# Leaky softmax of a fused graph network: a relu, an add with row minimum and one exponential in place of two exponentials and their maximum

**Trace summary.** The page is one execution under the profiler, slowest core; times in us unless marked ns, Lnnn a source line. Parts: engine busy times, 40 slices in busy tenths (PEclk is TensorE's granted clock), DMA queues, the critical chain, the costliest instruction groups (busy, mean ns, idle before and its releaser), DMA issues.

```text
span 2784.2 us, 53435 instructions
## 1 busy us (share of the span) xinstructions
PE 2669.2 (96%) x16771; PEld 2393.3 (86%) x16868; DVE 2296.3 (82%) x8507; ACT 2147.7 (77%) x3982; POOL 1690.8 (61%) x2197
## 2 busy tenths in 40 slices
PE   3699999999999999999999999999999999999997
PEld 2588888888888989898988898989888998998997
DVE  6998988888888888888888888888988777777774
ACT  4688888878787878787878788877878777776774
POOL 5556666556766655665676665565766645544655
PEclk7699999999999999999999999999999999999999
DMA  5221322122322121212221212221223111111121
GB/s 177 89 69 54 103 81 85 62 82 66 103 81 77 56 80 45 80 65 92 79 96 53 80 65 77 65 71 57 91 81 99 54 52 52 35 52 52 50 64 53
DMA packets 118590, 203.44 MB, mean 73 GB/s; under 512 B 12800, under 2 KB 85536, under 8 KB 118304
## 3 DMA queue, kind: packets, MB, share of 16 engines
q1 hardware_dynamic: 118304, 199.97, 22.0%
HBM read 116.05 MB, written 83.89 MB: 72 GB/s over the span
## 4 chain that ended last, share of the span: by engine, by line
PE 69%; DVE 14%; POOL 7%; issue 6%; ACT 3%; DMA 0%; DVEq 0%; SPq 0%; POOLq 0%; ACTq 0%
PE bank L603 32%; PE bank L586 26%; PE ps_u L562 5%; DVE st L944 3%; DVE g_lo L970 3%; POOL xo L372 3%; PE ps_u L644 2%; POOL rs L1258 2%; PE ps_s L557 2%; DVE ub L1025 2%; POOL hb L372 1%; DVE ub L1055 1%; PE ps_s L549 1%; DVE ub L939 1%; ACT g_hi L835 1%
## 5 line engine op out<-in xcount | busy, mean ns | idle before, releaser
L603 PE MATMUL bank<-w_hi,g_hi 128*128 128x256 f32 x3072 | 894.1, 291 | 18.7 <-DVE g_lo L970 18.0
L603 PE MATMUL bank<-w_hi,g_lo 128*128 128x256 f32 x3072 | 867.7, 282 | 0.0
L603 PE MATMUL bank<-w_lo,g_hi 128*128 128x256 f32 x3072 | 866.3, 282 | 0.0
L835 ACT ACTIVATE g_hi<-bank,b_eff 128x512 fp32r<-128x512 f32 x768 | 529.1, 689 | 431.9 <-PE bank L586 426.5
L970 DVE TENSOR_TENSOR g_lo<-bank,g_hi 128x512 fp32r<-128x512 f32 x768 | 517.0, 686 | 178.3 <-ACT bank L837 165.2
L586 PE MATMUL bank<-zt_hi,w_hi 128*128 128x512 f32 x1536 | 646.7, 421 | 9.5 <-DVE g_lo L970 4.1
L603 PEld LDWEIGHTS bank<-w_hi,g_hi 128*128 128x128 f32 x3072 | 581.3, 189 | 30.5 <-DVE g_lo L970 29.3
L586 PE MATMUL bank<-zt_hi,w_lo 128*128 128x512 f32 x1536 | 607.2, 395 | 0.0
L586 PE MATMUL bank<-zt_lo,w_hi 128*128 128x512 f32 x1536 | 606.4, 395 | 0.0
L603 PEld LDWEIGHTS bank<-w_lo,g_hi 128*128 128x128 f32 x3072 | 581.7, 189 | 0.8
L603 PEld LDWEIGHTS bank<-w_hi,g_lo 128*128 128x128 f32 x3072 | 581.1, 189 | 0.0
(11 more groups left out here) (98 smaller groups left out, 4235.0 us busy)
## 6 DMA issues: line engine op xcount, KB each, us to landing
xb<-x_scratch SPq DMA_DIRECT2D x88, 512.0 KB, 3.9
x_scratch<-xo SPq DMA_DIRECT2D x64, 512.0 KB, 4.6
xin<-in_x SPq DMA_DIRECT2D x38, 512.0 KB, 5.8
r_scratch<-elu_r SPq DMA_DIRECT2D x32, 512.0 KB, 3.0
xin<-r_scratch SPq DMA_DIRECT2D x32, 512.0 KB, 4.8
out<-xo SPq DMA_DIRECT2D x32, 512.0 KB, 3.2
m<-m_scratch SPq DMA_DIRECT2D x96, 128.0 KB, 3.9
x_scratch<-h SPq DMA_DIRECT2D x24, 512.0 KB, 2.9
```

What stands on the lines that cost most here:

```text
L603: mm = pe.matmul(y, g[:, c, r * P:(r + 1) * P], w[:, l, c, :], start=(c == 0 and n == 0), stop=(c == C - 1 and n == 2))
L835: act.activation(g_hi[:, c, :], block_in, ACT.Gelu, bias=bias).then_inc(g_hi_ready, 1)
```

**Starting point.**

| | before |
|---|---|
| time, median of 3 runs | 2784.17 us (2783.93 to 2784.34) |
| profiled execution, span | 2784.2 us |
| TensorE matmul busy | 2669.2 us (96%) |
| VectorE busy | 2296.3 us (82%) |
| ScalarE busy | 2147.7 us (77%) |
| GpSimd busy | 1690.8 us (61%) |
| chain that ended last | TensorE 69%, VectorE 14%, GpSimd 7%, issue 6%, ScalarE 3% |

**Computes.**

```python
# first attention, h = relu(layernorm(x))
scores = jax.nn.leaky_relu(f1[:, :, None] + f2[:, None, :], negative_slope=ALPHA)   # ALPHA = 0.2
scores = jnp.where(adj == 0, NEG_INF, scores)
attn = jax.nn.softmax(scores, axis=2)
h_prime = jnp.einsum('bnm,bmi->bni', attn, graph_input)
...
# three layers
for l in range(attn_w.shape[0]):
    si = x @ attn_w[l, :d]
    sj = x @ attn_w[l, d:]
    scores = si[:, :, None] + sj[:, None, :] + attn_b[l]
    scores = jnp.where(scores >= 0, scores, 0.2 * scores)
    scores = jnp.where(mask, scores, -jnp.inf)
    attn = jax.nn.softmax(scores, axis=-1)
    agg = jnp.einsum('bij,bjd->bid', attn, x)
    h = layernorm(x + agg, g1[l], beta1[l])
    ff = jax.nn.gelu(h @ W1[l] + b1[l], approximate=False) @ W2[l] + b2[l]
    x = layernorm(h + ff, g2[l], beta2[l])
```

**Patch.** For a score block s and a row term b the kernel now computes 0.2 (s + 4 relu(s + b)), which is the leaky relu less a constant of the row. ScalarE makes relu(4 s + 4 b); VectorE adds it to s, scales by -0.2 and takes the row minimum; ScalarE makes one exponential with its row sum; VectorE inverts the sum. The row terms, times 4, are made at the end of the step before. TensorE makes the scores of unit s + 2 ahead of the aggregate of unit s + 1 instead of after hidden chunk 1. The relu of the main layers stands after the first Gelu pair, that of the first attention after the high rows. The diff, cut to its core (the same renames stand in the fill steps and in the steps of the first chunk):

```diff
 EPS = 1e-5
 SLOPE = 0.2
+RISE = (1.0 - SLOPE) / SLOPE
+HUGE = 3.0e38
 BIG = 2.0 ** 100
...
                 hidden(0)
+                next_scores()
                 aggregates()
                 hidden(1)
-                next_scores()
                 first_turn()
...
-            def exps(e, scores, cols):
+            def above(e, scores, heads):
                 for t in range(T):
-                    src = scores[:, t * P:(t + 1) * P]
-                    act.activation(e[:, t, :], src, ACT.Exp, bias=cols[:, 0, t:t + 1])
-                    a = act.activation(src, src, ACT.Exp, bias=cols[:, 1, t:t + 1], scale=SLOPE)
+                    a = act.activation(e[:, t, :], scores[:, t * P:(t + 1) * P], ACT.Relu, bias=heads[:, t:t + 1],
+                                       scale=RISE)
+                return a
+            def exps(e, scores, lows, sums):
+                for t in range(T):
+                    a = act.activation(e[:, t, :], scores[:, t * P:(t + 1) * P], ACT.Exp, bias=lows[:, t:t + 1],
+                                       scale=-1.0, accum_out=sums[:, t:t + 1])
                 return a
...
+                def next_above():
+                    if live(s + 2):
+                        act.wait_ge(scores_ready, st.nth(s + 2))
+                        act.wait_ge(si_ready, st.nth(s + 2))
+                        above(e1, ps_s, si).then_inc(above_ready, 1)
+                def first_above():
+                    if v1 is not None:
+                        act.wait_ge(scores0_ready, st.nth0(v1))
+                        act.wait_ge(si0_ready, st.nth0(v1))
+                        above(e0, ps_s0, si0).then_inc(above0_ready, 1)
                 def next_exps():
                     if live(s + 2):
-                        act.wait_ge(cc_ready, st.nth(s + 2))
-                        exps(e1, ps_s, cc).then_inc(e12_ready, 1)
+                        act.wait_ge(low_ready, st.nth(s + 2))
+                        exps(e1, ps_s, low, rsum).then_inc(e_ready, 1)
                 def first_exps():
                     if v1 is not None:
-                        act.wait_ge(cc0_ready, st.nth0(v1))
+                        act.wait_ge(low0_ready, st.nth0(v1))
                         if v1:
                             act.wait_ge(et0_ps, st.nth0(v1 - 1))
-                        exps(e0, ps_s0, cc0).then_inc(e12_0_ready, 1)
+                        exps(e0, ps_s0, low0, rsum0).then_inc(e0_ready, 1)
...
                         act.wait_ge(g_hi_ready, st.nth(s, C, c + 1))
                         act.activation(block_in, block_in, ACT.Gelu, bias=bias).then_inc(gelu_done, 1)
+                        if c == 0:
+                            next_above()
                         if c == 1:
                             turned0()
-                        if c == 3:
-                            first_norm()
                 else:
                     turned0()
                 high_rows()
+                first_above()
                 if first_chunk:
                     make_rows()
                 next_exps()
...
-            def branch_biases(nth, u, scores, sm, dot, cols, per_head, steps_sem, ready):
-
-                dve.tensor_reduce(sm[:, 0, :], scores.rearrange("p (t m) -> p t m", t=T), AX, ALU.max)
-                if per_head is None:
-                    dve.tensor_copy(sm[:, 1, :], dot[:, 0, :]).then_inc(steps_sem, 1)
-                else:
-                    dve.tensor_scalar(sm[:, 1, :], dot[:, 0, :], per_head, None, ALU.add).then_inc(steps_sem, 1)
-                dve.wait_ge(steps_sem, nth(u, 3, 1))
-                dve.tensor_tensor(sm[:, 2, :], sm[:, 0, :], sm[:, 1, :], ALU.add).then_inc(steps_sem, 1)
-                dve.wait_ge(steps_sem, nth(u, 3, 2))
-                dve.scalar_tensor_tensor(out=sm[:, 3, :], in0=sm[:, 2, :], scalar=SLOPE, in1=sm[:, 2, :],
-                                         op0=ALU.mult, op1=ALU.max).then_inc(steps_sem, 1)
-                dve.wait_ge(steps_sem, nth(u, 3, 3))
-                dve.tensor_tensor(cols[:, 0, :], sm[:, 1, :], sm[:, 3, :], ALU.subtract)
-                dve.scalar_tensor_tensor(out=cols[:, 1, :], in0=sm[:, 1, :], scalar=SLOPE, in1=sm[:, 3, :],
-                                         op0=ALU.mult, op1=ALU.subtract).then_inc(ready, 1)
-
-            def weights(nth, u, e, scores, rs, ri, e12, e_done, r_done):
-
-                dve.wait_ge(e12, nth(u))
+            def row_lows(nth, u, taken, e, scores, lows, above_done, ready):
+                dve.wait_ge(above_done, nth(u))
+                dve.memset(taken, 0.0)
                 for t in range(T):
-                    ins = dve.scalar_tensor_tensor(out=e[:, t, :], in0=e[:, t, :], scalar=1.0,
-                                                   in1=scores[:, t * P:(t + 1) * P], op0=ALU.mult, op1=ALU.max,
-                                                   accum_out=rs[:, t:t + 1])
-                ins.then_inc(e_done, 1)
+                    src = scores[:, t * P:(t + 1) * P]
+                    ins = dve.tensor_tensor_reduce(src, src, e[:, t, :], -SLOPE, HUGE, ALU.add, ALU.min,
+                                                   lows[:, t:t + 1])
+                ins.then_inc(ready, 1)
+            def inverse_sums(nth, u, sums, inv, e_done, ready):
                 dve.wait_ge(e_done, nth(u))
-                dve.reciprocal(ri[:, :], rs[:, :]).then_inc(r_done, 1)
+                dve.reciprocal(inv[:, :], sums[:, :]).then_inc(ready, 1)
...
-                def next_biases():
+                def next_lows():
                     if live(s + 2):
-                        dve.wait_ge(scores_ready, st.nth(s + 2))
-                        if live(s + 1):
-                            dve.wait_ge(e12_ready, st.nth(s + 1))
-                        l2 = layer(s + 2)
-                        branch_biases(st.nth, s + 2, ps_s, small, dots[s % 2], cc, ab_col[:, l2:l2 + 1], max_steps,
-                                      cc_ready)
+                        row_lows(st.nth, s + 2, spare[:, 2 + T:3 + T], e1, ps_s, low, above_ready, low_ready)
+                def next_heads():
+                    if live(s + 3):
+                        dve.wait_ge(dots_ready, st.nth(s + 3, 2 * T))
+                        l3 = layer(s + 3)
+                        dve.tensor_scalar(si[:, :], dots[(s + 3) % 2][:, 0, :], ab_col[:, l3:l3 + 1], RISE,
+                                          ALU.add, ALU.mult).then_inc(si_ready, 1)
+                def first_heads():
+                    if v0 is not None:
+                        dve.wait_ge(dots0_ready, st.nth0(v0, 2 * T))
+                        dve.tensor_scalar(si0[:, :], dots0[:, 0, :], RISE, None, ALU.mult).then_inc(si0_ready, 1)
...
-                def next_weights():
+                def next_inverses():
                     if live(s + 2):
-                        weights(st.nth, s + 2, e1, ps_s, rsum, rinv, e12_ready, e_ready, rinv_ready)
-
-                def first_weights():
+                        inverse_sums(st.nth, s + 2, rsum, rinv, e_ready, rinv_ready)
+                def first_inverses():
                     if v1 is not None:
-                        weights(st.nth0, v1, e0, ps_s0, rsum0, rinv0[v1 % 2], e12_0_ready, e0_ready, rinv0_ready)
+                        inverse_sums(st.nth0, v1, rsum0, rinv0[v1 % 2], e0_ready, rinv0_ready)
...
                 sum_rows()
                 g_low(1)
                 first_variance()
-                next_biases()
+                next_lows()
                 g_low(2)
                 first_norm()
                 g_low(3)
                 if live(s - 1):
                     shift(st.nth, s - 1, mv2, rs2, nm2, rs2_ready, nm2_ready)
                 if only_middle(s):
-                    first_biases()
+                    first_lows()
                 next_dots(range(T // 2))
                 made_variance()
-                next_weights()
+                next_inverses()
                 made_shift()
                 if not only_middle(s):
-                    first_biases()
+                    first_lows()
                 next_dots(range(T // 2, T))
                 elu_sums()
-                first_weights()
+                first_inverses()
                 first_dots()
+                next_heads()
+                first_heads()
                 if late_piece(s) is not None:
```

More of the change, by code:

```diff
@@ L110, in build @@
         neg_half = sb("neg_half", [P, T])
-        spare = sb("spare", [P, 2 + T])
+        spare = sb("spare", [P, 4 + T])
         xb = [sb(f"xb{i}", [P, T, D]) for i in range(2)]
@@ L135, in build @@
         dots = [sb(f"dots_{i}", [P, 2, T]) for i in range(2)]
-        small = sb("small", [P, 4, T])
-        cc = sb("cc", [P, 2, T])
+        si = sb("si", [P, T])
+        low = sb("low", [P, T])
         rsum = sb("rsum", [P, T])
@@ L160, in build @@
         dots0 = sb("dots0", [P, 2, T])
-        small0 = sb("small0", [P, 4, T])
-        cc0 = sb("cc0", [P, 2, T])
+        si0 = sb("si0", [P, T])
```

(18 more changed lines are left out.)

**Outcome.** The edit hardly moved the run time (-0.41%).

The kernel after takes 2773.37 us (median of 5 runs, 2771.33 to 2773.98) against 2784.17 us (5 runs): ratio 0.9959, 95% interval 0.9946 to 0.9971, 10.8 us less. The profiled execution of after spans 2769.5 us and is the fastest of its five; the two traces lie 14.7 us apart, and what follows from them adds up to that figure.

What follows compares the result with a forecast made beforehand. It took TensorE to bound the steady part. From 2784.2 us it took 14 us off TensorE's waits and added 1 us for waits that don't shrink fully: 2771 us, range 2762 to 2782 us.

Steps and rivals of the forecast that it cites:

- its largest term: Second product's waits in steps that start a group of the first attention: 0.45 us off 31 waits, 14 us in all.
- The length of the list: VectorE, from reduction to next subtraction: biases of 1.41 us replaced by memset and four adds, estimated 0.95 us.
- The wait itself: TensorE's wait ahead of the second product, 0.58 us each, shrinks by what is taken out of VectorE's list.
- The number of steps: 31 waits taken as about one for each of the 32 steps that start a group of the first attention.
- The fill: Six fill steps: an added hop ahead of VectorE's statistics but less VectorE work, counted as 0 to -1 us.
- the row sums behind the last subtraction: VectorE's other saving (four maxima at 0.20 us, less a head term) frees nothing that TensorE waits for.
- The new order of TensorE's work: TensorE's own work is only reordered, scores before the aggregate; no cost of its own in the sum.
- The relus in the idle time of ScalarE: Four relus of at most 0.37 us, 1.5 us, should fit where ScalarE idles 1.73 us for TensorE.
- The strongest case against: Late VectorE sums and pushed-back Gelus cost each of 96 steps 0.15 us: 2798 us; slower overall was given 0.07.
- The add with row minimum on VectorE: Four adds at 0.21 us each, estimated from a 128x128 operation with row sum that starts every 0.20 us.

Runs made afterwards that it cites:

- the weights waiting for VectorE: Kernel after, with TensorE's turns of the softmax weights waiting for VectorE's inversion of the row sums instead of ScalarE's exponentials: 2773.99 us, ratio 0.9961.

**Why the prediction was right, and in which step it missed.**

**The main cause.** The kernel became 10.8 us faster mainly because VectorE's list became shorter, by 158 us of 2296. With fillers, instructions whose result nothing uses, that gave VectorE the work back (busy 2302.5 us), and everything else of the change kept, the kernel took 2785.93 us, ratio to before 1.0005 (0.9995 to 1.0014). The traces (14.7 us apart) show the same place by place, with one exception: the steps that start a group went from 548.6 to 543.2 and with the fillers to 549.2 us, steps 4 to 13 from 280.6 to 278.4 and 280.4 us, step 2 from 35.3 to 32.3 and 35.4 us. The exception is steps 1 and 3 of the 96 steps of the pipeline (0 to 95), two of the first and most crowded: 66.0 us before, 60.7 us after, 61.2 us with the fillers. Of these 5.3 us, 3.1 us were waits of TensorE for the softmax weights, which before passed through VectorE, and at most 1.7 us a fall of the clock. These waits stay away when either the list is short or the weights pass VectorE by, so this part is not shown to be the list's alone. In the total the fillers' own 2.9 us in the fill and in step 0 stand in for it.

With the filler ahead of the row minimum alone the kernel took 2782.51 us, with the one ahead of the inversion alone 2775.90 us. So the place that counts most is where the biases were, ahead of the last subtractions that TensorE's second product waits for.

**The total was right, 2771 us forecast and 2773.37 us measured, but its largest term was mis-sized.** Every step runs one feed-forward block, and some also start a group of four graphs of the first attention. In these TensorE's second product waits for VectorE's subtractions (31 waits, 18.0 us before). The prediction took 0.45 us off each of the 31 waits, 14 us. Four parts of that:

- The length of the list was right: 1.41 us became 1.01 us, 0.40 us less, where 0.45 us had been estimated.
- The wait itself did not shrink by that. In the step shown, two waits of 0.19 and 0.47 us became one of 0.46 us that ends 0.40 us sooner; over the whole span the waits fell from 18.0 to 15.1 us only. What the list lost moved the last subtraction, and with it the rest of the step, ahead.
- The number of steps was wrong. It called the 31 waits about one for each of 32 such steps. From step 5 to 71 there are only 23 of them. Six of the 31 waits, 5.9 of the 18.0 us, lie in steps 0 to 2, and some steps have two. Together those 23 steps lost 7.3 us.
- Not every one of them passed the 0.40 us on. In 15 steps of layers 1 and 2 and at the beginning of layer 3 they lost 0.3 to 0.5 us each (two early ones 0.6 and 1.0 us); six steps of layer 3 changed by -0.1 to +0.2 us. In that layer GpSimd makes a third pass over the output (the added residual). The row of VectorE in such a step of after, and that of the same instruction in a step of layer 1:

```profile
2021.42 0.59 DVE L968 TENSOR_SCALAR ve<-mv 128x4 f32<-128x4 f32 x1
```

```profile
1526.56 0.17 DVE L968 TENSOR_SCALAR ve<-mv 128x4 f32<-128x4 f32 x1
```

GpSimd in after, beside the first of them:

```profile
2019.17 2.83 POOL L374 TENSOR_TENSOR xo<-xo,xin 128x256 f32<-128x256 f32 x4 [0.16 <-POOL xo L374]
```

A VectorE instruction on 4 columns takes 0.59 instead of 0.17 us and ends at 2022.01, when GpSimd's pass ends (2022.00). It takes 0.59 us in all six of these steps of after, against 0.24 to 0.34 us in before, so that 0.26 to 0.35 of the 0.40 us saved are spent again. In the whole of after this instruction runs 256 times; 41 of them take over 0.3 us, and each of the 41 ends within 0.04 us of the end of one of GpSimd's passes. That the two engines hold each other up is argued from these ends, no run took it away. The Trainium skill, "Advanced Engine Details and Errata", section "VectorE Performance Modes", says that the second SBUF port of VectorE is shared with GpSimd and that the two will block each other in two-port modes; the two ends fit that.

**The fill and the first steps.** The prediction gave the fill 0 to -1 us, for a hop more and less work. The fill kept its 108.3 us (108.4 after), so that much was right. But steps 1 to 3, in which stages of the first attention run beside the first feed-forward blocks, had no term, and they gave 8.3 us in the trace (101.3 to 93.0). There VectorE was busy for up to 33.98 of 35.32 us, and the end of its list held up TensorE too: 3.1 us of waits for the softmax weights in steps 1 and 3. The prediction had taken the row sums behind the last subtraction, which made these weights, as work that frees nothing. And TensorE ran part of the time at its lower clock in before. A stretch of before in step 2, at two waits of TensorE (1.42 and 0.91 us):

```profile
205.00:211.00 6.00, 5.87 (x27) 5.88 (x28) 5.83 (x25) 4.06 (x16) 2.94 (x4) 0.50 0.16 46
```

The granted clock is 0.50, which is 1.2 GHz, while TensorE is busy for 5.87 of 6.00 us. After had two like waits (1.41 and 0.91 us) in that step and kept 1.00. All eight kernels traced here have these two waits (1.41 to 1.43 and 0.90 to 0.92 us). The clock fell beside them in four (before, both fillers, the weights waiting for VectorE, the old order put back) and not in the other four (after, the new order alone, either filler alone), so neither the waits nor the length of VectorE's list decides it, and what does was not settled. This share of the difference is at most 5.2 of the 8.3 us, and it is not shown to come from the change.

The rest is not the clock. With the new order alone and the old softmax, steps 1 to 3 took 99.0 us at full clock, 6.0 us more than after, also at full clock. With 0.9 us of filler ahead of the inversion they took 95.5 us instead of 93.0, again at full clock; with both fillers 96.6 us with one fall.

That such falls are not the same in each execution is a likely reason why the traces differ by 14.7 us and the medians by 10.8 us. Over 23 executions of before on one chip the mean granted clock went from 0.982 to 0.987, with 2788.17 us, the longest time, at 0.982 and 2782.45 us, the shortest, at 0.987. The Trainium skill, "TensorE: Matmul & The Clock Gate", Part 1, says that the number of matmuls run at the lower clock in the beginning changes from run to run of one kernel; the mean clocks of these executions differ too, though they do not tell where in the kernel.

**What else it said.** The new order of TensorE's work (the scores ahead of the aggregate) was taken as free. On the kernel before, the order alone made it 6.7 us slower (2791.98 us, ratio 1.0024, 1.0014 to 1.0034), since in step 0 the scores wait 10.12 us for VectorE's dots and now hold up the aggregate. In the kernel after this is hidden in part (step 0: 43.1 us, and 42.1 us with the old order back), which fits VectorE's shorter list. With the old order back the whole took 2770.31 us, ratio 0.9946 (0.9930 to 0.9963). The relus in the idle time of ScalarE were right: the four took 1.13 us, and ScalarE still idled 1.34 us before the next Gelu. The reason given, that the scores now come before the aggregate, was not needed: with the old order back and the relus one Gelu pair later they fitted as well. The strongest case against, 2798 us by late sums and late Gelus in every step, did not come: the steps of the other two kinds changed by -0.04 to 0.08 us in nearly all cases in the steady part. That the work behind the last subtraction frees nothing held in the later steps only, where 0.9 us of filler left them as they were; step 0 took 1.5 us and steps 1 to 3 took 2.5 us more with it.

**In short**, the direction and the mechanism (a shorter VectorE list, and a second product that gets its subtractions sooner) held; the term of 14 us was about half of that (7.3 us in steps 5 to 71), and a term of 8 us for the crowded first steps was missing. The two errors nearly cancelled, and that the total came out within 3 us is luck in that part.

**What to carry to other kernels.**

Count the steps that a saving reaches from the trace, not from the number of waits: one step can have two waits, and waits in the start belong to other conditions. Before you multiply a saving by the number of steps, look for the steps in which another engine is nearly full: there the whole of a list counts, not only what stands ahead of one wait. A reordering of the bounding engine that looks free should be priced in the step where its new first item is latest. And where either of two changes takes a wait away by itself, undoing one of them shows nothing: undo both before you call one of them free.

**What the runs showed of the hardware.**

An exponential with its row sum on 128x128 is two instructions on ScalarE, an activation and a read of the accumulator. In after, one such pair:

```profile
1536.16 0.37 ACT L732 ACTIVATE e<-ps_s,low 128x128 f32<-128x128 f32 x1
1536.42 0.19 ACT L732 ACTIVATION_READ_ACCUMULATOR e<-ps_s,low 128x1 f32 x1
1536.52 0.36 ACT L732 ACTIVATE e<-ps_s,low 128x128 f32<-128x128 f32 x1
```

The pairs start 0.34 to 0.36 us apart, against 0.25 us for one exponential without a sum before (1549.31 to 1549.56 us on ScalarE's timeline). The add with row minimum on VectorE starts every 0.25 us, where 0.21 us had been estimated from the maximum with row sum. The relus beside Gelu brought no further load of a function table: 190 loads in both kernels, 95 of them ahead of Gelu and 94 ahead of the exponentials. The Trainium skill, "ScalarE: Activation LUTs", section "Table sets: the hidden batching unit", says that relu is in every set, and the trace agrees.
